# Degree one-hots from 16-bit operands with adjacent columns, flags applied by VectorE alone, 445 columns placed by product

## What was changed

The one-hots are laid out with the columns adjacent (number, column) where the numbers were adjacent (column, number), and all operands of the comparisons are 16-bit: the low parts, tiles and flags are kept as f16, and the numbers, which lay in PSUM as f32, are spread by ScalarE over 34 columns into SBUF as f16, in three parts. The low one-hot is compared in three instructions. The flags of all 34 columns are applied by VectorE in one instruction; before, ScalarE took 18 of them. TensorE reads its operands with a step of 34 elements. BY_PRODUCT goes from 425 to 445 (89 batches), and GpSimd scatters 390 columns in batches of 39.

```diff
--- before.py
+++ after.py
@@ -47,14 +47,14 @@
 ETILES = (2 * TILES * P + EXPERTS * (P - 1)) // P
 EW = EXPERTS * KH * D
 NOWHERE = 2 * TILES * P
-BY_PRODUCT = 425
+BY_PRODUCT = 445
 FIRST = EC - BY_PRODUCT
 PAIRS = (TILES + 1) // 2
 DEG = -(-EC // PAIRS)
 EPS = 1e-5
 SHIFT = 7
 LOOP, NO_TILE = 64, 56
-BY_ACT = 18
+LOW_PARTS = ((0, 60), (60, 111), (111, P))
 assert FULL < EC and 1 << SHIFT == P and GRP == 1 and TILES < NO_TILE < LOOP and SLOTS_EVEN % BATCH == 0 and DEG * PAIRS >= EC
 
 
@@ -157,7 +157,9 @@
     k.s_tick, k.s_meet, k.s_decoded = sem("tick"), sem("all_engines_met"), sem("slots_decoded")
     k.s_own = sem("own_rows_weighted")
     hots = 2 * DEG * (P + 2 * TILES) // 2
-    k.loop = k.work[:, hots:hots + EC]
+    k.loop16 = k.work[:, hots:hots + EC].bitcast(F16)[:, 0:EC]
+    k.low16 = k.edge[11].bitcast(F16)[:, 0:EC]
+    k.high16 = k.slot_row[:, :].bitcast(F16)[:, 0:EC]
     k.fixed = k.work[:, hots + EC:TILES * P + 3 * EC]
 
 
@@ -233,7 +235,7 @@
             dve.memset(k.acc[:, TILES - 1, 0:D], 0.0).then_inc(s_pad, 1)
             dve.memset(k.edge[7].bitcast(I32)[:, FULL:EC], NO_TILE * P).then_inc(s_pad, 1)
             dve.memset(k.edge[8].bitcast(I32)[:, FULL:EC], 0).then_inc(s_pad, 1)
-            hi, lo, key = k.edge[10], k.edge[11], k.slot_row[:, 0:EC]
+            hi, lo, key = k.edge[10], k.low16, k.slot_row[:, 0:EC]
             equal, packed = k.edge[1], k.edge[6].bitcast(I32)
             val = k.edge[2]
             src, dst, tmp = (k.edge[i].bitcast(I32) for i in (7, 8, 9))
@@ -418,9 +420,8 @@
     with nc.Block() as block:
         @block.scalar
         def _(act):
-            act.activation(placing.numbers, k.iota[:, :], ACT.Copy).then_inc(placing.s_deg, 1)
+            placing.spread_numbers(act)
             for i in range(PAIRS):
-                placing.loops_by_scalar(act, i)
                 for t in k.context.pair(i):
                     k.context.split(act, t)
             placing.root(act)
@@ -460,7 +461,6 @@
         def _(dve):
             for i in range(PAIRS):
                 placing.degree_hots(dve, i)
-                placing.loops_by_vector(dve, i)
             placing.invert(dve)
             dve.wait_ge(k.context.s_summed, TILES)
             dve.reciprocal(krec, k.bank[6][:, P:P + 1]).then_inc(s_norm, 1)
@@ -668,8 +668,8 @@
                 link(dve.tensor_scalar(tabf[:, h * GH:(h + 1) * GH], k.bank[5 + h][0:1, 0:GH], TILES - 1.0, None, ALU.min))
             link(dve.tensor_copy(k.table[:, :], tabf))
 
-            link(dve.tensor_scalar(k.loop, hi, float(LOOP), None, ALU.is_ge))
-            link(dve.scalar_tensor_tensor(out=hi, in0=k.loop, scalar=-float(LOOP), in1=hi, op0=ALU.mult, op1=ALU.add))
+            link(dve.tensor_scalar(k.loop16, hi, float(LOOP), None, ALU.is_ge))
+            link(dve.scalar_tensor_tensor(out=k.high16, in0=k.loop16, scalar=-float(LOOP), in1=hi, op0=ALU.mult, op1=ALU.add))
 
         @block.scalar
         def _(act):
@@ -750,28 +750,29 @@
 
 
     BATCH = 5
-    COLS = 41
+    COLS = 39
 
     def __init__(self, k):
         self.k, self.linked = k, 0
         B = self.BATCH
 
-        self.hi, self.lo = k.edge[10], k.edge[11]
-        self.numbers = k.bank[5][:, 0:P]
+        homes = (k.stage[:, 0:1024], k.slot_dst[:, :].bitcast(F32), k.stats[:, :, :].rearrange("p t a -> p (t a)"))
+        self.numbers = [home.bitcast(F16)[:, 0:(end - at) * DEG].rearrange("p (n c) -> p n c", c=DEG)
+                        for home, (at, end) in zip(homes, LOW_PARTS)]
         self.s_scaled = k.sem("place_scaled")
         self.spot_packed = k.wts[0:EP, 5 * EC:7 * EC].bitcast(I32).rearrange("p (a c) -> p a c", a=2)
         self.for_dve = k.wts[0:EP, 0:3 * EC].rearrange("p (a c) -> p a c", a=3)
         self.for_act = k.wts[0:EP, 2 * EC:5 * EC].rearrange("p (a c) -> p a c", a=3)
         hots = k.work[0:EP, 0:DEG * (P + 2 * TILES)].bitcast(F16)
-        self.lo_hot = [hots[:, b * DEG * P:(b + 1) * DEG * P].rearrange("p (c n) -> p c n", c=DEG) for b in range(2)]
+        self.lo_hot = [hots[:, b * DEG * P:(b + 1) * DEG * P].rearrange("p (n c) -> p n c", c=DEG) for b in range(2)]
         hots = hots[:, 2 * DEG * P:]
-        self.hi_hot = [hots[:, 2 * b * DEG * TILES:2 * (b + 1) * DEG * TILES].rearrange("p (c n) -> p c n", c=DEG)
+        self.hi_hot = [hots[:, 2 * b * DEG * TILES:2 * (b + 1) * DEG * TILES].rearrange("p (n c) -> p n c", c=DEG)
                        for b in range(2)]
         self.fixed = [k.fixed.bitcast(I32)[:, 128 * b:128 * b + 2 * self.COLS].rearrange("p (a c) -> p a c", a=2)
                       for b in range(2)]
         self.s_hot, self.s_mm, self.s_deg, self.s_fixed, self.s_loaded, self.s_fin = (
             k.sem(f"place_{x}") for x in ("one_hot", "product", "degree", "fixed", "loaded", "finish"))
-        self.s_loop = [k.sem(f"place_loop_one_hot{b}") for b in range(2)]
+        self.s_loop = k.sem("place_loop_one_hot")
         self.s_put = [k.sem(f"place_put{b}") for b in range(2)]
         spent = k.keys[0:EP, :].bitcast(F16)
         wide = 930
@@ -900,44 +901,39 @@
     def degree_columns(self, i):
         return i * DEG, min((i + 1) * DEG, EC)
 
+    def spread_numbers(self, act):
+        for numbers, (at, end) in zip(self.numbers, LOW_PARTS):
+            row = self.k.iota[:, at:end].rearrange("p (n a) -> p n a", a=1).to_broadcast([P, end - at, DEG])
+            act.activation(numbers, row, ACT.Copy).then_inc(self.s_deg, 1)
+
     def degree_hots(self, dve, i):
 
         b, (at, end) = i % 2, self.degree_columns(i)
-        if i == 0:
-            dve.wait_ge(self.s_deg, 1)
+        n = end - at
+
+        def column(of, rows):
+            return of[:, at:end].rearrange("p (a c) -> p a c", a=1).to_broadcast([EP, rows, n])
         if i >= 2:
             dve.wait_ge(self.s_mm, i - 1)
-        for hot, of, width in ((self.lo_hot, self.lo, P), (self.hi_hot, self.hi, TILES)):
-            row = self.numbers[:, 0:width].rearrange("p (a n) -> p a n", a=1).to_broadcast([EP, end - at, width])
-            column = of[:, at:end].rearrange("p (c a) -> p c a", a=1).to_broadcast([EP, end - at, width])
-            dve.tensor_tensor(hot[b][:, 0:end - at, 0:width], row, column, ALU.is_equal).then_inc(self.s_hot, 1)
-
-    def loops_by_vector(self, dve, i):
+        for part, (first, last) in enumerate(LOW_PARTS):
+            if i == 0:
+                dve.wait_ge(self.s_deg, part + 1)
+            dve.tensor_tensor(self.lo_hot[b][:, first:last, 0:n], self.numbers[part][:, :, 0:n],
+                              column(self.k.low16, last - first), ALU.is_equal).then_inc(self.s_hot, 1)
+            if part == 0:
+                dve.tensor_tensor(self.hi_hot[b][:, 0:TILES, 0:n], self.numbers[0][:, 0:TILES, 0:n],
+                                  column(self.k.high16, TILES), ALU.is_equal).then_inc(self.s_hot, 1)
+        dve.wait_ge(self.s_hot, 4 * (i + 1))
+        dve.tensor_tensor(self.hi_hot[b][:, TILES:2 * TILES, 0:n], self.hi_hot[b][:, 0:TILES, 0:n],
+                          column(self.k.loop16, TILES), ALU.mult).then_inc(self.s_loop, 1)
+
+    def degree_products(self, pe, i):
 
         b, (at, end) = i % 2, self.degree_columns(i)
-        dve.wait_ge(self.s_hot, 2 * (i + 1))
-        n = min(BY_ACT, end - at - 1)
-        hot = self.hi_hot[b][:, n:end - at, :]
-        flag = self.k.loop[:, at + n:end].rearrange("p (c a) -> p c a", a=1).to_broadcast([EP, end - at - n, TILES])
-        dve.tensor_tensor(hot[:, :, TILES:2 * TILES], hot[:, :, 0:TILES], flag, ALU.mult).then_inc(self.s_loop[0], 1)
-
-    def loops_by_scalar(self, act, i):
-
-        b, (at, end) = i % 2, self.degree_columns(i)
-        act.wait_ge(self.s_hot, 2 * (i + 1))
-        for c in range(min(BY_ACT, end - at - 1)):
-            hot = self.hi_hot[b][:, c, :]
-            ins = act.activation(hot[:, TILES:2 * TILES], hot[:, 0:TILES], ACT.Copy, scale=self.k.loop[:, at + c:at + c + 1])
-        ins.then_inc(self.s_loop[1], 1)
-
-    def degree_products(self, pe, i):
-
-        b, (at, end) = i % 2, self.degree_columns(i)
-        pe.wait_ge(self.s_hot, 2 * (i + 1))
-        for one in self.s_loop:
-            pe.wait_ge(one, i + 1)
+        pe.wait_ge(self.s_hot, 4 * (i + 1))
+        pe.wait_ge(self.s_loop, i + 1)
         for c in range(end - at):
-            mm = pe.matmul(self.k.bank[4][:, 0:2 * TILES], self.lo_hot[b][:, c, :], self.hi_hot[b][:, c, :],
+            mm = pe.matmul(self.k.bank[4][:, 0:2 * TILES], self.lo_hot[b][:, :, c], self.hi_hot[b][:, :, c],
                            start=at + c == 0, stop=at + c == EC - 1)
         mm.then_inc(self.s_mm, 1)
 
@@ -947,12 +943,12 @@
         dve.wait_ge(self.s_mm, PAIRS)
         dve.tensor_scalar(k.small[:, 0, :], k.bank[4][:, 0:TILES], 1.0, None, ALU.add).then_inc(self.s_deg, 1)
         dve.tensor_scalar(k.own[:, :], k.bank[4][:, TILES:2 * TILES], 1.0, None, ALU.add).then_inc(self.s_deg, 1)
-        dve.wait_ge(self.s_deg, 4)
+        dve.wait_ge(self.s_deg, 6)
```

(4 more changed lines are left out.)

## What the kernel has to compute

```python
row = jnp.concatenate([edge_index[0], loop])
col = jnp.concatenate([edge_index[1], loop])
deg = jax.ops.segment_sum(jnp.ones_like(row, dtype=jnp.float32), row, num_segments=n_nodes)
dinv = jax.lax.rsqrt(deg)
norm = dinv[row] * dinv[col]
...
msg = h[col] * norm[:, None]
out = jax.ops.segment_sum(msg, row, num_segments=n_nodes)
```

## Baseline

| | us |
|---|---|
| time, median of 3 runs (4504.83 to 4509.47) | 4506.63 |
| the profiled execution's own time | 4501.89 |
| its span | 4500.2 |
| degree one-hots on VectorE, start to end | 220.56 to 402.6 |
| degrees inverted, rows scaled | 407.8 to 424.6 |
| placing products on TensorE, 85 batches (4.05 us each) | 428.2 to 772.2 |
| scatter issues on GpSimd, 410 | 221.5 to 759.2 |
| slots loaded back | from 768.4 |

### Its profile

The page is one execution under the profiler, slowest core; times in us unless marked ns, Lnnn a source line. Parts: engine busy times, 40 slices in busy tenths (PEclk is TensorE's granted clock), DMA queues, the critical chain, the costliest instruction groups (busy, mean ns, idle before and its releaser), DMA issues. The chain is left out here.

```text
span 4500.2 us, 75353 instructions
## 1 busy us (share of the span) xinstructions
PE 3740.8 (83%) x12655; PEld 1899.3 (42%) x12656; DVE 2736.6 (61%) x5270; ACT 2117.0 (47%) x5763; POOL 3006.9 (67%) x3107
## 2 busy tenths in 40 slices
PE   3676998878778777799999999789999998679993
PEld 1354444444444444233333333233434444356662
DVE  8798888444444444466666666466666666554445
ACT  2266998444444444344444444345454544323221
POOL 1377776777777777577777777577777777444441
PEclk9788999799999999999999999999999999889997
DMA  2001001444444444577777777577777787611115
GB/s 83 0 2 58 0 1 33 122 132 128 131 130 130 132 127 131 167 219 220 221 221 218 221 218 222 172 217 222 221 220 221 221 257 220 192 57 61 60 58 191
DMA packets 274236, 658.90 MB, mean 146 GB/s; under 512 B 62155, under 2 KB 116362, under 8 KB 274156
## 3 DMA queue, kind: packets, MB, share of 16 engines
q0 software_dynamic: 191264, 556.55, 42.2%
q1 hardware_dynamic: 72096, 90.33, 5.9%
q10 hardware_dynamic: 10796, 11.14, 0.7%
HBM read 592.93 MB, written 65.78 MB: 146 GB/s over the span
## 5 line engine op out<-in xcount | busy, mean ns | idle before, releaser
L1339 POOL DMA_INDIRECT sb_work<-feats,sb_index x2424 | 2323.5, 959 | 811.5 <-issue 670.8
L1425 PE MATMUL bank<-sb_work 128*128 128x512 f32 (+1 forms) x4848 | 2089.4, 551 | 297.1 <-DMA sb_work<-feats,sb_index 250.7
L1364 DVE TENSOR_TENSOR sb_acc<-sb_acc,bank 128x512 f32 (+1 forms) x2424 | 1447.7, 597 | 1098.0 <-PE bank L1425 736.7
L1425 PEld LDWEIGHTS bank<-sb_work 128*128 128x128 f32 x4848 | 844.7, 195 | 1353.1 <-DVE sb_acc L1364 642.7
L1472 ACT ACTIVATE sb_work<-sb_iota,sb_slot_row 128x128 f32<-128x128 f32 x2424 | 769.9, 388 | 271.4 <-PE bank L1425 261.4
L1456 ACT ACTIVATE sb_index<-sb_slot_dst 128x8 int32 (+1 forms) x306 | 61.1, 202 | 1072.9 <-PE bank L1425 1062.9
L886 POOL DMA_INDIRECT slots<-sb_work x410 | 405.9, 990 | 130.0 <-issue 121.9
L1159 PE MATMUL bank<-sb_wts,sb_stage 128*128 128x512 f32 (+1 forms) x1176 | 451.2, 527 | 2.2 <-ACT sb_stage L1128 2.2
L1475 ACT ACTIVATE sb_work<-sb_work,sb_ones 128x512 f32<-128x512 f32 x606 | 437.3, 722 | 19.7
L855 PE MATMUL bank<-sb_work 128*128 128x440 f16 x1700 | 331.6, 351 | 25.5 <-DVE sb_work L822 13.1
L1159 PEld LDWEIGHTS bank<-sb_wts,sb_stage 128*128 128x128 f32 x1176 | 226.3, 193 | 203.1 <-issue 188.8
(11 more groups left out here) (294 smaller groups left out, 3024.5 us busy)
## 6 DMA issues: line engine op xcount, KB each, us to landing
sb_work<-feats,sb_index POOLq DMA_INDIRECT x2424, 3.6
feats<-sb_acc SPq DMA_DIRECT2D x98, 256.0 KB, 3.7
sb_work<-results SPq DMA_DIRECT2D x6, 1792.0 KB, 16.6
slots<-sb_work POOLq DMA_INDIRECT x410, 2.1
feats<-sb_acc SPq DMA_DIRECT2D x1, 6272.0 KB, 22.6
resid<-sb_mixing SPq DMA_DIRECT2D x49, 128.0 KB, 1.9
sb_stage<-resid SPq DMA_DIRECT2D x49, 128.0 KB, 3.5
y_rows<-sb_wts SPq DMA_DIRECT2D x49, 128.0 KB, 3.4
```

What stands on the lines that cost most here:

```text
L1339: pool.indirect_dma_start(out=self.ring[:, s, 0:self.width], out_offset=None, in_=k.feats[self.layer][:, :], in_offset=bass.IndirectOffset ...
L1364: dve.tensor_tensor(k.acc[:, bass.ds(t, 1), 0:self.width], k.acc[:, bass.ds(t, 1), 0:self.width], k.bank[j % self.BANKS][:, 0:self.width]. ...
L1425: pe.matmul(k.bank[j % self.BANKS][:, 0:self.width], self.hot[:, j, :], self.ring[:, j, 0:self.width], start=True, stop=True).then_inc(sel ...
```

## Measured

The edit cost 1.7% of the run time.

| | before | after |
|---|---|---|
| time, median | 4505.73 us (4504.15 to 4509.47) | 4583.56 us (4579.83 to 4587.47) |
| ratio after / before, 95% interval | | 1.0174 (1.0157 to 1.0190) |
| profiled execution, time and span | 4501.89, 4500.2 us | 4587.47, 4585.7 us |
| degrees inverted, from | 407.8 us | 475.7 us |
| first placing product | 428.2 us | 495.9 us |

The change cost 78 us by the medians. The profiled execution after is the slowest of its four, and its span is 85.5 us longer; of these, 67.9 us have come about where the degrees are inverted, 15.5 us more while the placing products run (four batches more), and 83.7 us stand at the first gather. Little is added behind it.

The account below looks back on a forecast made before the run. The later of the placing chain (end near 736 us) and scatter chain (near 757) was to bound the slot load; 757 against 768 saves 11 us, up to 30 if the stall is milder: 4492 us, range 4472 to 4510.

Parts of the forecast that it names:

- VectorE's gain: Degree stage: VectorE needs 4.5 us a pair of tiles instead of 7.41, if two 16-bit elements pass per step.
- TensorE's time: Degree products: strided operands may make TensorE the slower engine, 5.4 us a pair; 25 pairs save about 50 us.
- a way to the other side: Degree products: strided reads could triple their 53.1 us, about 4574 us in all; slower by over 0.2% had 0.13.
- The split: Placing and scattering: four added batches cost 16 us; the scatter chain gives up 20 columns, 26 us.
- The scatters: GpSimd's scatter chain: VectorE's two-input SBUF comparisons cost it 20 to 25 us; it ends near 757 and decides.

## Afterwards

### Why the prediction was wrong

The forecast was 4492 us, faster by 0.3%; the kernel took 4583.56 us, slower by 1.7%. **The main cause is that TensorE's moving operand, the tile's one-hot with its flags, is now read every 34th element.** 34 degree products took 1.69 us at the full clock before and take 6.16 us after. With that operand alone strided the kernel took 4580.03 us (one run), with the stationary operand, the low one-hot, alone strided 4491.1 us (one run), with both read adjacent 4492.65 us (its degrees are wrong numbers, its work is the same): without the strided reads the change would be 13 us faster than the kernel before, and they cost 91.

**VectorE's gain: right.** The forecast was that VectorE would need 4.5 us for a pair of tiles, which is one of the 25 groups of 34 columns, if two 16-bit elements pass a step. With TensorE's reads adjacent, so that nothing holds VectorE up, a pair took 4.47 us against 7.41 before. Between the comparisons of 2040 and 578 elements in that kernel lie 0.76 us, 0.52 ns an element; before, between those of 4352 and 1666 elements lay 2.80 us (4.682 less 1.883), 1.04 ns an element, twice as much. The row of the shorter one, in the kernel before:

```profile
L913 DVE TENSOR_TENSOR sb_work<-bank,sb_work 128x1666 f16<-128x1666 f32 x24 | 45.2, 1883 | 0.0
```

The Trainium skill, "VectorE: DVE Perf Modes", section "What auto-detection actually checks", has the two-element rate of a two-input instruction go with every tensor being 16-bit with a step of 1; by that rule, the trace agrees. The change met both conditions at once, 16-bit operands and no repeated inner column, and no run separates them.

**TensorE's time: the step that failed.** The forecast gave a pair 5.4 us, saying that TensorE might become the slower engine because its operands are strided. That number was an allowance and rested on no row. Measured are 10.23 us, so the 25 pairs took about 121 us more than was summed. Two parts make it up. The products went from 1.7 to 6.16 us. And the context's work behind them takes 4.25 us (308.69 to 312.94), against 2.93 us (297.63 to 300.56) in the kernel with adjacent reads, where TensorE is busy for 2.91 of these 2.93 us. The granted clock is 0.63 there after the change, a mix of 1.2 and 2.4 GHz; between 223 and 340 us it is 0.78 in the changed kernel and 0.97 with adjacent reads. The clock falls right behind the 6 us of strided products, though TensorE shows as busy throughout. Behind a step of 4 elements in the moving operand, where 34 products take 3.24 us, it stays at 1.00; behind steps of 8 and 16 (6.12 and 6.23 us) it is 0.63. So 1.3 us of each pair, some 33 us in all, are a second price of the same reads. That split is worked out from the traces; no run has products at the full price with the clock unchanged behind them, and why the clock falls there stays open.

The forecast also named a way to the other side, reads 34 elements apart that triple the products' 53.1 us and use up TensorE's waiting of 55 us, for 4574 us. That was the right mechanism, with nearly the right size (151.8 us, 2.9 times). That its total came so close is in part luck: the products grew by 98.7 us where 106 were put, and the context's slower work was not in it. On TensorE's timeline the products' 98.7 us and the context's 24 (all its products together), less the 54.9 us of waiting, make 68 us, and the degrees are inverted 67.9 us later. What was wrong was the weight: slower had a chance of 0.13. Nothing in the rows spoke for a mild price of the step, and the whole gain hung on it.

The Trainium skill, "Advanced Engine Details and Errata", section "SBUF Cachelines", states lines of 16 bytes and a penalty when each access goes to another line. The measured time does stop rising at 16 bytes. The Trainium skill, "SBUF — State Buffer", section "Door 1: The DMA port swizzle", has 8 elements of bf16, also 16 bits, as how far one can step for free; here a step of 4 elements already cost 1.9 times and 8 cost 3.6 times for the moving operand, and the measurement decides.

**The split: right.** Four batches were to cost 16 us. With the split alone moved the slots were loaded 16.1 us later and the kernel took 13 us longer (ratio 1.0032, 1.0022 to 1.0042).

**The scatters: right, but no longer decisive.** The forecast had GpSimd lose 20 to 25 us under two-input comparisons from SBUF and end near 757 us. With TensorE's reads adjacent, the last scatter was issued at 755.84 us; with the degrees as before and the same 390 columns, at 732.1 us, although that kernel started them 2.6 us later. The loss is 26 us, a little over the forecast. In the kernel with adjacent reads the scatters do set the end, and the whole ran 4492.65 us. That this meets the forecast of 4492 within 1 us is in part luck: its scatters started 2.4 us earlier than those of the kernel before (219.1 against 221.5 us). In the changed kernel the slots wait for the placing chain until 93 us after the last scatter is issued, and none of this shows.

### What to carry to other kernels

A layout that suits the engine which writes a tile has to be priced at the engine that reads it. Before the one-hots are turned so that VectorE runs at double rate, look how TensorE reads them. In these shapes (f16, 128 by 98) the moving operand was free up to a step of 2 elements, and the stationary one took a step of 34 for 0.5 us in 34 products. And an engine that waits is not safe for that: TensorE waited 55 of 189 us before these products, and the step took that and more. A term that the whole gain hangs on, and for which no row has a price, needs a range as wide as the ignorance, or a small run of its own first.

### What the runs showed of the hardware

- The moving and the stationary operand pay quite differently for a step: with a step of 34, 6.05 us against 2.21 us for 34 products of 128 by 98, where adjacent reads take 1.71 us.
- For the moving operand in f16 the time of 34 products is 1.71, 1.74, 3.24, 6.12, 6.23 and 6.05 us at steps of 1, 2, 4, 8, 16 and 34 elements; for the stationary one 1.71, 1.71, 1.71, 2.25, 2.33 and 2.21 us.
- The strided products show TensorE as 100% busy, yet the granted clock falls behind them: 0.97 in the products, 0.63 in the next 4 us. With the stationary operand alone strided it is 0.99 on average between 223 and 340 us. Behind moving reads with a step of 4 it is 1.00.
- A two-input instruction of VectorE that reads SBUF with both inputs holds up GpSimd's indirect DMA issues: 1.395 us on average with TensorE's reads adjacent, while VectorE compares without a gap (71 issues), against 0.965 us of an undisturbed one. In the kernel before, the comparisons had one of their inputs in PSUM, and the issues beside them took 0.97 us.
